# Decoder layer on eight cores: one list of work per engine instead of a shared table of steps, weights split by column halves, residual in place, later weight loads on ScalarE's queue

**Trace summary.** One profiled execution on the slowest core, in us unless ns is written; L12 is line 12 of the kernel. 1 busy time (PEld: TensorE's weight loads), 2 busy tenths in 40 slices (PEclk: granted clock), 3 DMA queues, 4 the chain that ended last, 5 costly groups with the idle time before them and its releaser, 6 DMA issues.

```text
span 390.1 us, 8504 instructions; the slowest of 8 cores (374.3 to 390.1 us)
## 1 busy us (share of the span) xinstructions
PE 342.3 (88%) x2864; PEld 308.8 (79%) x2864; DVE 246.7 (63%) x981; ACT 209.4 (54%) x699; POOL 121.4 (31%) x129
## 2 busy tenths in 40 slices
PE   0089699799897889889999999999999979999995
PEld 0089588698796778879887899987889869889994
DVE  1675487736665496487767754667657677758442
ACT  2446367465574267555746874576559434835100
POOL 3233041222424132353321343352414532262102
PEclk9999989589999999999999999999999985999556
DMA  7947585633400023513002214130000000000000
GB/s 200 305 141 207 157 257 170 189 83 131 121 20 1 29 81 110 164 40 97 3 29 78 86 55 109 27 111 29 0 3 2 3 1 29 0 2 3 27 0 27
DMA packets 20055, 30.45 MB, mean 78 GB/s; under 512 B 2230, under 2 KB 9910, under 8 KB 20014
## 3 DMA queue, kind: packets, MB, share of 16 engines
q1 hardware_dynamic: 20014, 29.93, 25.6%
HBM read 19.96 MB, written 9.96 MB: 77 GB/s over the span
## 4 chain that ended last, share of the span: by engine, by line
PE 57%; DVE 13%; issue 9%; DMA 8%; POOL 7%; ACT 5%; SPq 1%; DVEq 0%; POOLq 0%; ACTq 0%
PE ps_f L542 8%; PE ps_f L543 7%; PE ps_f L544 7%; PE ps_mo L587 6%; PE ps_t L745 6%; POOL prob L1280 4%; ACT prob L869 4%; PE ps_s L730 4%; PE ps_mo L573 4%; PE ps_av L774 3%; DMA bias_scratch<-c_s 3%; PE ps_s L573 3%; PE ps_av L768 2%; DMA at<-in_wq 2%; PE ps_f L628 2%
## 5 line engine op out<-in xcount | busy, mean ns | idle before, releaser
L869 ACT ACTIVATE prob<-prob,low 128x128 f32<-128x128 f32 x256 | 99.6, 391 | 72.9 <-DVE low L1180 72.5
L1280 POOL TENSOR_TENSOR prob<-prob,inv 128x512 f32<-128x512 f32 x64 | 68.3, 1067 | 163.0 <-DVE inv L1189 162.9
L1200 DVE COPY prob_t<-ps_t 128x512 f32<-128x512 f32 x64 | 43.9, 686 | 42.0 <-PE ps_t L745 42.0
L745 PE MATMUL ps_t<-const,prob 128*128 128x128 f32 x256 | 42.9, 293 | 7.0 <-POOL prob L1280 6.8
L869 ACT ACTIVATION_READ_ACCUMULATOR prob<-prob,low 128x1 f32 x256 | 48.0, 188 | 0.0
L745 PEld LDWEIGHTS ps_t<-const,prob 128*128 128x128 f32 x256 | 29.5, 146 | 14.6 <-POOL prob L1280 10.2
L1180 DVE CUSTOM_DVE_ANT_0 prob<-ps_s,bias 128x128 f32<-128x128 f32 x128 | 29.5, 285 | 12.1 <-PE ps_s L730 7.0
L1180 DVE CUSTOM_DVE_ANT_0 prob<-ps_s,const 128x128 f32<-128x128 f32 x128 | 29.3, 284 | 6.2 <-PE ps_s L730 6.1
L628 PE MATMUL ps_f<-toep,r_st 120*128 120x256 f32 x64 | 16.1, 340 | 16.4 <-DVE r_st L987 13.1
L587 PE MATMUL ps_mo<-wp_s,at 128*128 128x256 f32 x128 | 29.1, 381 | 0.0
L999 DVE TENSOR_TENSOR c_s<-ps_f,const 128x512 f32<-128x512 f32 x32 | 21.8, 683 | 8.7 <-PE ps_f L628 6.4
(11 more groups left out here) (182 smaller groups left out, 954.6 us busy)
## 6 DMA issues: line engine op xcount, KB each, us to landing
bias_scratch<-c_s SPq DMA_DIRECT2D x32, 256.0 KB, 2.5
bias<-bias_scratch SPq DMA_DIRECT2D x32, 256.0 KB, 3.4
raw<-in_x_t SPq DMA_DIRECT2D x4, 256.0 KB, 4.3
at<-in_wv SPq DMA_DIRECT2D x2, 512.0 KB, 8.7
raw<-in_ctx_t SPq DMA_DIRECT2D x4, 256.0 KB, 2.8
wp_s<-in_wproj SPq DMA_DIRECT2D x1, 1024.0 KB, 10.8
xn<-in_x SPq DMA_DIRECT2D x4, 256.0 KB, 3.9
x<-in_wfc_t SPq DMA_DIRECT2D x4, 256.0 KB, 2.7
```

The source lines that it names most:

```text
L745: last = nc.tensor.transpose(TP[:, h * T:(h + 1) * T], prob[k % 2][:, h * T:(h + 1) * T], ident[:, :])
L869: nc.scalar.activation(p[:, h * T:(h + 1) * T], p[:, h * T:(h + 1) * T], ACT.Exp, bias=low[k % 2][:, h:h + 1], scale=-1.0, accum_out=total ...
L1200: nc.vector.tensor_copy(prob_t[k % 2][:, :], TP[:, :]).then_inc(prob_out[kind], 1)
L1280: nc.gpsimd.tensor_tensor(p, p, inv[k % 2][:, :].unsqueeze(2).to_broadcast([P, 4, T]), ALU.mult).then_inc(normed[kind], 1)
```

**Timings so far.**

| | before |
|---|---|
| median of 3 runs | 395.69 us (392.86 to 395.98) |
| span of the profiled execution, slowest core (6) | 390.1 us |
| span of all cores | 374.3 to 390.1 us |
| granted clock of TensorE, die 0 / die 1 | 0.951 / 0.948 |
| busy share of TensorE / VectorE / ScalarE / GpSimd | 88% / 63% / 54% / 31% |
| instructions | 8504 |
| moved by DMA | 30.45 MB, 78 GB/s |

**Task.**

```python
# self-attention: 16 heads of 64, causal, with a relative bias that depends on the token (10 bases)
Q = X @ Wq + bq;  K = X @ Wk;  V = X @ Wv;  R = X @ Wr + br
extra  = einsum('bhtn,ntp->bhtp', R, D_ntT)           # D_ntT[n, t, p] = b_nd[n, t - p]
logits = Q K^T / sqrt(64) + bias + extra
x = layernorm(x + softmax(logits) V @ Wproj + bproj)
# cross-attention: 16 heads of 16, causal, keys and values from ctx_1024
x = layernorm(x + softmax(qh / 4 @ kh^T, causal) vh @ Wo.T)
# experts: 8, hidden 128; every token takes its best 2
gates = softmax of the top 2 router logits, 0 for the others
hmid  = gelu(einsum('th,eih->tei', x, w_fc))
x = layernorm(x + einsum('teh,te->th', einsum('tei,ehi->teh', hmid, w_proj), gates))
```

**Patch.**

1. The table STEPS goes; ORDER gives each engine its own list. "S", "T", "W", "E", "A", "M", "I", "P", "N" are the slots' parts (scores, transposes, product with V; exp, copy out; mask, inverse, copy; normalise), which before had a fixed place in each step. The lists also place each DMA.
2. Wq, Wk and Wv are loaded and split by column halves (both 128-row chunks of 512 columns) rather than by row chunks; the order is q, k, v of half 0, then of half 1. Q, K and V wait for their own half.
3. Weights 7 to 18, Wproj, Wo and bproj are loaded by ScalarE's DMA queue; constants go ahead of the weights on SyncE's.
4. The residual row is loaded into x1, and the sums and norms work in place (x1, x2); the tiles xn, y and ax go (qx takes the cross-attention's output).
5. The experts' hidden values have their own ring of two buffers and two high/low pairs, rather than space in `at`, `qkv` and `x2_t`.

The table of steps and the lists are shown in their first lines.

```diff
-STEPS = {
-    -7: ("XS@0 SPLIT/0@0", "R/0@0 SPLIT/1@0 CONST@0", ""),
-    -6: ("SPLIT/2@0", "", "SPLIT/3@0 RS/0@0 SPLIT/4@0"),
-    -5: ("", "", "C/0@0 SPLIT/5@0"),
-    -4: ("C/1@0 SPLIT/6@0 R/1@0", "", "Q/0@0 RS/1@0"),
-    -3: ("", "", "K/0@0"),
-    -2: ("C/2@0", "XS@1", "Q/1@0 C/3@0"),
-    -1: ("R/2@0", "V/0@0 R/3@0", "RS/2@0 Q/2@0"),
...
+ORDER = {
+    "PE":
+        "R@0 R/1@0 Q@0 C@0 K@0 C/1@0 V@0 R/2@0 C/2@0 K/1@0 C/3@0 S/0 V/1@0 K/2@0 C/4@0 C/5@0 R/3@0 Q/1@0 Q/2@0 T/0 "
+        "R@1 C/6@0 C/7@0 S/2 K/3@0 R/1@1 T/1 C@1 C/1@1 W/0 R/2@1 S/4 V/2@0 C/2@1 C/3@1 T/2 Q/3@0 T/3 K@1 R/3@1 "
...
+    "ACT":
+        "LW/7@0 SPLIT@0 SPLIT/1@0 SPLIT/2@0 LWO@0 R@0 LBP@0 LW/8@0 SPLIT/3@0 R/1@0 Q@0 SPLIT/4@0 K@0 V@0 R/2@0 "
+        "SPLIT/5@0 SPLIT/6@0 SPLIT/7@0 K/1@0 SPLIT/8@0 V/1@0 K/2@0 E/0 LW/9@0 Q/1@0 R/3@0 Q/2@0 LW/10@0 R@1 E/1 "
...
+    "DVE":
+        "XS@0 CONST@0 SPLIT@0 SPLIT/1@0 RS@0 SPLIT/2@0 C@0 RS/1@0 C/1@0 SPLIT/4@0 C/2@0 C/3@0 RS/2@0 XS@1 SPLIT/6@0 "
...
+    "SP":
+        "XS@0 LBR@0 LCO@0 LTO@0 LBQ@0 LW@0 LW/1@0 LW/2@0 XS@1 LW/3@0 PAD@0 LW/4@0 LW/5@0 C@0 LW/6@0 C/1@0 C/2@0 B@0 "
...
+        def half(src, halves_of, j, factor):
+            return [(src.rearrange("(k p) n -> p k n", p=P)[:, :, j * 512:(j + 1) * 512],
+                     [t[:, :].rearrange("p (k n) -> p k n", k=KC)[:, :, j * 512:(j + 1) * 512] for t in halves_of], factor)]
+
         split_w = whole(wr, wr_s, 4 * R3, 1.0)
-        split_w += chunks(wq, wq_s, HD, -1.0 / 8.0) + chunks(wk, wk_s, HD, 1.0) + chunks(wv, wv_s, HD, 1.0)
+        for j in range(2):
+            split_w += half(wq, wq_s, j, -1.0 / 8.0) + half(wk, wk_s, j, 1.0) + half(wv, wv_s, j, 1.0)
...
+        def load_w(eng, n):
+
+            earlier = [j for j in range(n) if stage_of(j) == stage_of(n)]
+            if earlier:
+                wait_split(eng, earlier[-1] + 1)
+            eng.dma_start(stage(n), split_w[n][0]).then_inc(ld_w[stage_of(n)], 16)
...
+                elif what == "LDX":
+                    need(sp, pe["X1T"], g - 1)
+                    need(sp, ev["WO"], g - 1)
+                    if g == 1:
+                        wait_split(sp, NW)
+                    sp.dma_start(x1[g % 2][:, :].rearrange("p (s e) -> p s e", s=2), x_g[g]).then_inc(ld_xn, 16)
...
+                if g == 0 and n % 2 == 0 and what in ("Q", "K", "V"):
+                    wait_split(te, "QKV".index(what) + 2 + 3 * (n // 2))
...
-            for t in range(FIRST, END):
-                first, second, third = table.get(t, ([], [], []))
-                for it in first:
-                    item(it)
-                if t % 2:
-                    score_pair(t + 1)
+            for it in items_of("PE"):
+                if it[0] == "S":
+                    score_pair(it[1])
+                elif it[0] == "T":
+                    turn(it[1])
+                elif it[0] == "W":
+                    weigh_pair(it[1])
                 else:
-                    weigh_pair(t - 2)
-                for it in second:
-                    item(it)
-                turn(t)
-                for it in third:
                     item(it)
...
+                elif what == "LW":
+                    load_w(act, n)
...
-                    if n == 0 and g < NG - 1:
-                        act.wait_ge(pe["WP"], sum(u[0] == "WP" for u in mob_users[:mob_users.index(("MO", 0, g))]))
-                        need(act, h_lo, 4 * g)
-                    elif n == 0:
-
-                        act.wait_ge(summed["A"], 4 * NG)
+                    if n >= 2:
+                        wait_low(act, n - 2, g)
+                    elif g:
+                        wait_low(act, n + 2, g - 1)
                     nc.scalar.activation(hidden_of(it), packed(F, it), ACT.Gelu).then_inc(ev["FC"], 1)
...
-                    free_y(it)
-                    nc.vector.tensor_tensor(y[:, :], MOB[:, :], xn[:, :], ALU.add).then_inc(ev["WP"], 1)
+                    nc.vector.tensor_tensor(x1[g % 2][:, :], MOB[:, :], x1[g % 2][:, :], ALU.add).then_inc(ev["WP"], 1)
```

More of the change, by code:

```diff
@@ L34, with items_of, banks_of, slot_halves @@
           "WO": 1, "X2T": 1, "RT": 1, "GT": 1, "FC": 4, "GB": 4}
-STEPS = {
[79 rows of a table removed]
-}
-def schedule(groups):
+ORDER = {
[19 rows of a table added]
+    "ACT":
[14 rows of a table added]
+    "DVE":
[21 rows of a table added]
+    "POOL":
[13 rows of a table added]
+}
+def items_of(engine):
+    return [(w.split("@")[0].split("/")[0], int((w.split("@")[0] + "/0").split("/")[1]), int((w + "@0").split("@")[1]))
+            for w in ORDER[engine].split()]
+def banks_of():
+    return {it: j % 3 for j, it in enumerate(it for it in items_of("PE") if it[0] in BANKED)}
+def slot_halves(groups):
     halves = [("A", 0)]
@@ L139, in schedule @@
         halves += [("A", g), ("B", g - 1)]
[L140 to L148, removed]
+    return halves + [("B", groups - 1)]
 SPLITS = 7 + 12
@@ L175, in decoder_kernel @@
     assert T == P and E == 2 * P and DQ == 64 and XD == 16 and I == P and NE == 8 and R3 <= P
-    halves, FIRST, END, table = schedule(NG)
+    halves = slot_halves(NG)
     SLOTS = HALF * len(halves)
[L179 to L185, removed]
+    BANK = banks_of()
+    on_pe, on_dve = items_of("PE"), items_of("DVE")
+    mob_users = [it for it in on_pe if it[0] == "WP" and it[1] == 0 or it[0] == "MO" and it[1] == 0 and it[2] < NG - 1]
+    raw_users = [it for it in on_dve if it[0] in ("XS", "CS")]
     def before(users, it):
@@ L266, in decoder_kernel @@
         vx = sb("vx", 2 * H * 2 * XD)
-        ax = sb("ax", KC * N2)
         x2 = sb("x2", 2 * E)
@@ L277, in decoder_kernel @@
         g_t = sb("g_t", N2, F32R, GR)
-        hg = [sb(f"hg{j}", 2 * N2, F32R) for j in range(3)]
-        hg_hi, hg_lo = [hg[0], hg[1], x2_t[0]], [hg[2], x2_t[1]]
+        hid = [sb(f"hid{j}", 2 * N2) for j in range(2)]
+        hg = [pair(f"hg{j}", 2 * N2) for j in range(2)]
         S = [ps("ps_s0"), ps("ps_s1")]
@@ L349, in x2_t_of, with ring, low_of, high_of @@
             return x2_t if g < NG - 1 else x1_t
+        def ring(it):
+            return 4 * it[2] + it[1]
         def hidden_of(it):
-            m = it[1] % 4
-            return both((at if it[2] < NG - 1 else qkv)[:, m * 512:(m + 1) * 512], it)
+            return both(hid[ring(it) % 2][:, :], it)
+        def low_of(it):
+            return both(hg[ring(it) % 2][1][:, :], it)
+        def high_of(it):
+            return both(hg[ring(it) % 2][0][:, :], it)
         def x3_of(g):
-            return xn if g < NG - 1 else y
+            return x2_of(g)
         def mo_bank(n, g):
@@ L379, in wait_low @@
                 eng.wait_ge(h_lo, 4 * g + (n // 2 if g == NG - 1 else n) + 1)
-        def chunks(src, halves_of, cols, factor):
-            return [(src[k * P:(k + 1) * P], [t[:, k * cols:(k + 1) * cols] for t in halves_of], factor) for k in range(KC)]
         def whole(src, halves_of, cols, factor):
@@ L456, in load_raw, with item @@
                 sp.dma_start(raw[:, :].rearrange("p (k n) -> p k n", k=KC), src).then_inc(done, 16)
[L458 to L470, removed]
-            for t in range(FIRST, END):
-                ahead = slot(t + 3)
-                if ahead and ahead[0] == "A":
-                    _, g, m = ahead
+            def item(it):
+                what, n, g = it
+                if what == "LW":
+                    load_w(sp, n)
+                elif what in ("XS", "CS"):
+                    load_raw(it)
+                elif what == "LBR":
+                    sp.dma_start(br_s[0:R3, :], br[:, :]).then_inc(ld_br, 16)
+                elif what == "LTO":
+                    sp.dma_start(c_s[0][0:R3, :], b_diag[:, :]).then_inc(ld_toep, 16)
+                elif what == "LCO":
+                    sp.dma_start(const[:, :], consts[:, :]).then_inc(ld_const, 16)
+                elif what == "LBQ":
+                    sp.dma_start(bq_s[:, :], bq[:, :]).then_inc(ld_bq, 16)
+                elif what == "PAD":
+                    sp.wait_ge(const_pool, 1)
+                    sp.dma_start(scratch[:, :].rearrange("k (t w) -> t k w", w=ROW)[:, :, 4 * T:ROW],
+                                 c_s[1][:, 0:T].unsqueeze(1).to_broadcast([P, 8, T])).then_inc(pad_w, 16)
+                elif what == "B":
+                    m = n
                     sp.wait_ge(bias_w[m], 16 * (g + 1))
@@ L482, in _ @@
                                  ).then_inc(bias_r[m], 16)
-                for it in [it for part in table.get(t, ([], [], [])) for it in part]:
-                    what, n, g = it
-                    if what in ("XS", "CS") and raw_users[0] != it != raw_users[-1]:
-                        load_raw(raw_users[raw_users.index(it) + 1])
-                    elif what == "C":
-                        sp.wait_ge(ev["C"], 8 * g + n + 1)
-                        passed(sp, sp_passed)
-                        need(sp, bias_r[n], 16 * g)
-                        if g == 0 and n == 0:
```

(186 more changed lines are left out.)

9 lines of the change are left out of this document (removed), and 131 rows, old and new, of tables (ORDER, STEPS).

**Outcome.** Run time went down by 6.1%.

The changed kernel takes 369.45 us in the median (366.23 to 371.18), the kernel before 394.27 us on the same chip (392.78 to 395.98). The ratio is 0.9388, with a 95% interval of 0.9318 to 0.9457: 6.1% faster, where 385 us was forecast. In some executions the cores of one die run at a lower granted clock and take some per cent longer; the times given here leave such executions out.

What follows compares the result with a forecast made beforehand. The prediction took TensorE to bound the kernel almost everywhere, so only idle time or slow clock could go. Its sum: 395.7 - 5 - 2 (start) - 4 (middle), tail 0, = 385 us rounded; 374 to 396 in 8 of 10 cases.

Steps and rivals of the forecast that it cites:

- TensorE bounds the kernel: Almost everywhere: matmuls cover 342 of 391 us, unchanged by the change; only idle time (about 48.7 us) or slow clock can go.
- The low clock: Last 41 us, mean clock 0.66: nothing ties it to the order of work, so nothing is booked.
- Start: 7 us: Kernel start: -5 us as Q can start near 16 us instead of 22, and -2 us for the c_s wait.
- The 2 us booked for the wait for c_s: Start: -2 us booked for TensorE's wait of 3.1 us for c_s.
- The fear that constants ahead of the weights delay the first R: Start, from the opposing case: constants ahead of SPLIT/0 delay the first R; with ScalarE's weight loads, 4 us lost if so.
- Middle: a sixth of the 24.1 us idle: Between first 20 and last 41 us: free placement, earlier residual row and separate hidden buffers take small pieces, -4 us.
- Tail: 0: Kernel end: Gelu's added wait costs what placement gives, so 0 booked.
- a wait of Gelu: Tail: Gelu's added wait for the low half two items back, costing what placement gives.
- The other side: Start loses 4 us, two-deep hidden ring 5 us in the experts, 4 us gained: 401 us; slower by over 1% 0.10.

**Why the prediction was wrong: the idle time of the middle was put at a third, and the clock at nothing.**

The main cause of the measured outcome is the order of the work in the middle of the kernel, from the ninth of the 64 softmax slots (four heads each) to the experts of the first group. With that stretch alone put back into the order of the step table on all engines, and everything else of the change kept, the kernel took 396.5 us, 0.75% more than the kernel before (ratio 1.0075, 1.0032 to 1.0118), where the changed kernel takes 369.5. In the middle of the changed kernel TensorE's idle time fell from 13.5 to 0.9 us.

1. *TensorE bounds the kernel, and only idle time or slow stretches of the clock can be taken away.* Right. There are 2864 matmuls in both, and at a clock of 1.00 in the middle a matmul takes 0.109 us in both (180.5 us for 1649 and 169.1 us for 1556). The idle time of the kernel before is 47.8 us rather than 48.7, as its span ends at 390.1 us and not at 391.
2. *The low clock is not tied to the order of work and is booked at nothing.* **This step failed.** For the same 2864 matmuls TensorE was busy 13.0 us less on the slowest cores (342.3 and 329.3 us, at a clock of 0.931 and 0.966), and 8.2 us less in the mean of the eight cores. That busy time goes with the clock is seen inside one execution of the kernel before: behind slot 48 two cores took 92.8 us at 0.95 and 104.9 us at 0.82 for the same 768 matmuls. A part of it hangs on the order: with the middle put back, TensorE was busy for 173.9 us there at a clock of 0.98, and in the changed kernel for 168.8 us at 1.00, for the same 1555 matmuls (mean of the cores). What sets the clock stays open.
3. *Start: 7 us, since Q can start near 16 us instead of 22.* About right in size and right in the step, not in the form. The first Q matmul starts at 15.4 us instead of 22.9 (median of the cores), and the wait of 10.1 us for the stacked relative rows is gone. But slot 8 is reached no earlier, 86 against 83 us on the slowest cores (83.1 and 82.7 in the median of the cores); the chain of waits on the way there goes through two transfers of bias rows, 9.0 and 8.7 us long. What is gained is 77 matmuls done ahead by then, 8.4 us at 0.109 us each, less the 3 us: 5.4 us, and 6.3 us in the mean of the cores. It is cashed later, where TensorE is the limit. The 2 us booked for the wait for c_s, the bias rows on their way to DRAM, did not come: that wait grew from 3.1 to 7.1 us. The fear that constants ahead of the weights delay the first R came true (the first wait of TensorE lasts 12.8 us instead of 9.1), and the start was won in spite of it.
4. *Middle: a sixth of the 24.1 us idle between 20 and 350 us, 4 us.* **This is the term that was mis-sized, three times too small.** TensorE's idle time between slots 8 and 48 fell from 13.5 to 0.9 us. The waits before were short and many: eleven for GpSimd's normalising, 5.7 us in all, none over 1.2 us, then VectorE's norm and copies and one of ScalarE's. I took small pieces for something that a new order catches only in part. Nearly all of them went: the new lists put a group of matmuls between the scores of a slot and its transposes (a projection of 12 matmuls lasts about 1.4 us), and the projections of later groups are free to move.
5. *Tail: 0.* Right as a sum, by luck: behind slot 48 both kernels take 113 us. The price named was a wait of Gelu; what happened is two other movements. Idle time grew by 6.5 us (8.6 to 15.1), 4.4 us of it now in three waits for GpSimd's normalising, and the granted clock rose from 0.82 to 0.90. The busy time per matmul fell from 0.136 to 0.125 us, 8.5 us over 768 matmuls; 16 matmuls more cost 2.0.
6. *The other side: weight loads on ScalarE and the two-deep hidden ring cost 4 and 5 us.* Neither showed as a loss of that size. With all loads issued by SyncE again the kernel took 366.9 us (ratio 0.9304, 0.9245 to 0.9363), against 372.3 us for the changed kernel on the same chip (0.9428, 0.9362 to 0.9494): the second queue is no part of the gain. The ring and the residual in place were not tried apart. Alone they win nothing, as the kernel with the old order of the middle has them too; whether the new order could stand without them is not shown. In the kernel before the hidden values lay in the tile that also collects the attention's output, and the new order begins the experts of group 0 while the last self-attention fills that tile.

The ledger of the slowest cores, by stages. Start: 5.4 us. Middle: 24 us shorter, of which 12.6 us are idle time, 1.3 us are matmuls that took a little less each, and 10.1 us are 93 matmuls done elsewhere (77 ahead, 16 in the end). End: those 16 matmuls in the same time, 1.7 us. The sum is 21.0 us, as the spans say (390.1 and 369.1 us). Forecast were 7, 4 and 0. By kind, the same 21.0 us are 8.0 us of idle time and 13.0 us of busy time; in the mean of the cores, 20.5 us are 12.3 and 8.2. The 11 us of idle time that the forecast booked thus lie near what all idle time lost, but only because the end gave back half of what the middle won.

The column halves are a part of the start's gain: with row chunks instead, in the same order as far as it can stand, two executions took 375.7 and 377.2 us beside 372.3. With the start alone in the old order two executions took 387.0 and 392.1 us. The parts do not add up, since the old orders of start and of middle leave more idle time with the new buffers and loads than they did in the kernel before (25.7 against 19.5 us up to slot 0, 19.1 against 13.4 us between slots 8 and 48); they show where the gain comes from, and bound it from above.

Over the whole span TensorE's busy share went from 88 to 89% only, though the time fell by 6%: both the idle time and the busy time at a low clock shrank. The page "Perfetto Trace Analysis" of the Trainium skill, section "Optimization Strategy", advises to find the gaps of the most contended engine within a regime and the semaphore behind each; cut at slots 8 and 48, the share went from 93 to 99% in the middle, and that is where most of the gain was.

**What to carry to other kernels.**

When one engine is the limit and its program order is fixed, add up all its idle time in the stretch where it is the limit, and ask for each wait whether independent work lies later in its own list. Many waits of about a microsecond behind a short chain of other engines can nearly all be filled, and then the whole sum is the estimate, not a sixth of it. Here that held for the middle, where later projections were free to move; behind slot 48 the idle time grew by 6.5 us. Hold busy time for the same instructions against each other too: here it fell by 13.0 us where idle time fell by 8.0. Compare two orders at equal places of the work rather than at equal times, and count the instructions done: a start that ends no earlier may have won its microseconds as work done ahead. Test such a change by permuting one stretch and leaving the rest.

**What the runs showed of the hardware.**

- The granted clock of the records reads 1.00 over the first 20 us, yet the first matmuls are slower than later ones: in the chain of the kernel after, behind 12.8 us in which TensorE had no work, matmuls of 256 columns take 0.21 us each from 13.3 to 16.5 us, and 0.12 us after that. In the kernel before the same is seen from 22.0 to 25.4 us, behind the wait of 10.1 us.

```profile
13.32 0.21 PE ps_f L529
...
16.83 0.12 PE ps_f L528
```

- Issuing the later weight loads on a second queue changed nothing that TensorE could feel (530 matmuls in 85 us with one queue, 528 in 86 us with two).
- The clock behind slot 48 was 0.82 in one kernel and 0.90 in the other for nearly the same matmuls, with TensorE busier in the one with the lower clock (104.5 against 98.0 us). It is no matter of the program alone: in the one execution of the kernel before the eight cores had 0.82 to 0.95 there, in that of the changed kernel 0.88 to 0.95.
